# Row maxima later in the step, row maximum in two buffers, and the final normalization inside the last chunk

### What does this kernel compute?

```python
x   = layernorm(x + self_attention(x))           # 64 x 128 x 256, banded, 16 heads
x   = layernorm(x + differential_attention(x, ctx))
# soft mixture of experts, on x
logits   = einsum('bmd,dnp->bmnp', x, phi)        # 64 experts of 32 slots: 2048 columns
dispatch = softmax(logits, axis=0)                # over the batch of 64
combine  = softmax(logits.reshape(b, m, 2048), axis=-1)
slots = einsum('bmd,bmnp->bnpd', x, dispatch)
y     = einsum('bnpd,nde->bnpe', slots, W) + b
out   = einsum('bnpd,bmnp->bmd', y, combine)
x   = layernorm(x + out)                          # the final normalization
```

### What was edited?

The row maximum of a quad leaves `maxima` and runs later in VectorE's step, behind the first slot remainder. The running row maximum lives in two buffers, so that the new one is written straight into its place; negation and difference move to the next step. The final normalization, which ran after the loop, runs quad by quad inside the loop, one to three steps behind the accumulation of the last chunk: residual load, addition in two halves, squares, power, normalization in two halves, store. The loop has five more steps for it. The residual buffers lie on logits that are no longer read by then.

```diff
-        f_rowmax, f_newmax, f_rowdiff = (carve([B]) for _ in range(3))
-        f_chunkmax = carve([2, B])
+        f_rowdiff = carve([B])
+        f_chunkmax, f_rowmax = carve([2, B]), carve([2, B])
...
-        used[0] = ffn_start
-        res_ring = carve([4, Q4, D])
+        ring_start = ffn_start + NALL % RINGQ * Q4 * P
+        used[0] = ring_start
+        RES = 4
+        res_ring = carve([RES, Q4, D])
         norm_junk = carve([2, D])
-        n_rsum, n_total, n_negmean, n_squares, n_veps, n_rstd = (carve([B]) for _ in range(6))
-        assert used[0] <= ffn_start + RINGQ * Q4 * P
-        NORM_GROUP = 16
+        n_rsum, n_total, n_negmean, n_squares, n_veps, n_rstd = (carve([NQ, Q4]) for _ in range(6))
+        RES_SLOTS = -(-(used[0] - ring_start) // (Q4 * P))
+        RES_FREE = NALL - RINGQ + RES_SLOTS
+        assert NALL % RINGQ + RES_SLOTS <= RINGQ and RES_FREE + C_LAG < NALL - NQ + O_LAG
+        ADD_AT, SQUARE_AT, VAR_AT, NORM_AT, STORE_AT = (NALL - NQ + O_LAG + n for n in (1, 1, 2, 3, 4))
+        T_LAST = NQ + STORE_AT
+
+        def final_at(t, offset):
+
+            return t - offset if 0 <= t - offset < NQ else None
...
@@ SyncE, in the step loop @@
+                k = final_at(t, ADD_AT - 2)
+                if k is not None:
+                    if k == 0:
+                        sp.wait_ge(sig["f_combine"], RES_FREE)
+                        sp.wait_ge(sig["f_d_shifted"], RES_FREE)
+                    if k >= RES:
+                        sp.wait_ge(sig["f_added"], Q4 * (k - RES + 1))
+                    load_rows(k)
+                k = final_at(t, STORE_AT)
+                if k is not None:
+                    sp.wait_ge(sig["f_normed"], Q4 * (k + 1))
+                    sp.dma_start(out[k * Q4:(k + 1) * Q4].rearrange("b s d -> s b d"), acc[:, k * Q4:(k + 1) * Q4, 0:D]).then_inc(sig["out_stored"], DMA)
+
+            sp.wait_ge(sig["out_stored"], DMA * NQ)
...
@@ ScalarE @@
+            def squares_of(k):
+
+                act.wait_ge(sig["f_negmean"], k + 1)
+                for j in range(Q4):
+                    if Q4 * k + j > 1:
+                        act.wait_ge(sig["f_squares"], Q4 * k + j - 1)
+                    nc.scalar.activation(norm_junk[:, j % 2], acc[:, Q4 * k + j, 0:D], ACT.Square, bias=n_negmean[:, k, j:j + 1],
+                                         accum_out=n_squares[:, k, j:j + 1]).then_inc(sig["f_squares"], 1)
...
                     slots_hi(s, 1)
+                k = final_at(t, SQUARE_AT)
+                if k is not None:
+                    squares_of(k)
...
@@ VectorE @@
+            def row_maxima(l):
+
+                c, k = l // NQ, l % NQ
+                dve.wait_ge(sig["f_logits_read"], l + 1)
                 nc.vector.reduce_max(f_chunkmax[:, c % 2, k * Q4:(k + 1) * Q4], logits[:, l % RINGQ], AX.X).then_inc(sig["f_chunkmax"], 1)
...
                 dve.wait_ge(sig["f_chunkmax"], (c + 1) * NQ)
                 if c:
                     dve.wait_ge(sig["f_rowmax"], c)
-                    nc.vector.tensor_tensor(f_newmax, f_rowmax, f_chunkmax[:, c % 2], ALU.max).then_inc(sig["f_newmax"], 1)
+                    nc.vector.tensor_tensor(f_rowmax[:, c % 2], f_rowmax[:, (c - 1) % 2], f_chunkmax[:, c % 2], ALU.max).then_inc(sig["f_rowmax"], 1)
                 else:
-                    nc.vector.tensor_copy(f_newmax, f_chunkmax[:, c % 2]).then_inc(sig["f_newmax"], 1)
+                    nc.vector.tensor_copy(f_rowmax[:, 0], f_chunkmax[:, 0]).then_inc(sig["f_rowmax"], 1)
                 dve.wait_ge(sig["f_group_max"], (c + 1) * GROUPS)
                 if c >= 2:
                     dve.wait_ge(sig["f_d_shifted"], (c - 1) * NQ)
                 nc.vector.reduce_max(f_max[:, c % 2], f_group_max.rearrange("p j n -> p n j"), AX.X).then_inc(sig["f_max"], 1)
-                dve.wait_ge(sig["f_newmax"], c + 1)
+
+            def factor_differences(c):
...
-                nc.vector.tensor_copy(f_rowmax, f_newmax).then_inc(sig["f_rowmax"], 1)
...
+                    nc.vector.tensor_tensor(f_rowdiff, f_rowmax[:, (c - 1) % 2], f_rowmax[:, c % 2], ALU.subtract).then_inc(sig["f_rowdiff"], 1)
...
+            def row_scales(k):
+
+                dve.wait_ge(sig["f_acc"], Q4 * (NALL - NQ + k + 1))
+                rows = slice(Q4 * k, Q4 * (k + 1))
+                if k == 0:
+                    dve.wait_ge(sig["f_combine"], RES_FREE)
+                    dve.wait_ge(sig["f_d_shifted"], RES_FREE)
+                nc.vector.reciprocal(n_rsum[:, k], acc[:, rows, D:DA].rearrange("p b o -> p (b o)")).then_inc(sig["f_n_rsum"], 1)
+
+            def add_rows(k, half):
+
+                dve.wait_ge(sig["f_n_rsum"], k + 1)
+                dve.wait_ge(sig[f"f_res{k % RES}"], DMA * (k // RES + 1))
+                for j in (2 * half, 2 * half + 1):
+                    b = Q4 * k + j
+                    nc.vector.scalar_tensor_tensor(acc[:, b, 0:D], acc[:, b, 0:D], n_rsum[:, k, j:j + 1], res_ring[:, k % RES, j],
+                                                   ALU.mult, ALU.add, accum_out=n_total[:, k, j:j + 1]).then_inc(sig["f_added"], 1)
+
+            def means_of(k):
+
+                dve.wait_ge(sig["f_added"], Q4 * (k + 1))
+                nc.vector.tensor_scalar(n_negmean[:, k], n_total[:, k], -1.0 / D, None, ALU.mult).then_inc(sig["f_negmean"], 1)
+
+            def variance_of(k):
+
+                dve.wait_ge(sig["f_squares"], Q4 * (k + 1))
+                nc.vector.tensor_scalar(n_veps[:, k], n_squares[:, k], 1.0 / D, LN_EPS, ALU.mult, ALU.add).then_inc(sig["f_veps"], 1)
+
+            def normalise(k, half):
+
+                dve.wait_ge(sig["f_rstd"], k + 1)
+                for j in (2 * half, 2 * half + 1):
+                    b = Q4 * k + j
+                    nc.vector.tensor_scalar(acc[:, b, 0:D], acc[:, b, 0:D], n_negmean[:, k, j:j + 1], n_rstd[:, k, j:j + 1],
+                                            ALU.add, ALU.mult).then_inc(sig["f_normed"], 1)
...
                 between(t, l, e)
+                added, squared, normed = (final_at(t, at) for at in (ADD_AT, VAR_AT, NORM_AT))
+                if added is not None:
+                    row_scales(added)
+                    add_rows(added, 0)
                 if y is not None:
                     y_lo(y, 0)
                 if s is not None:
                     slots_lo(s, 0)
+                if added is not None:
+                    add_rows(added, 1)
+                    means_of(added)
+                if squared is not None:
+                    variance_of(squared)
+                if l is not None:
+                    row_maxima(l)
                 if o is not None:
                     for j in range(Q4):
                         accumulate(o, j)
+                if normed is not None:
+                    normalise(normed, 0)
...
                    slots_lo(s, 1)
+                if normed is not None:
+                    normalise(normed, 1)
...
@@ GpSimd, in the step loop @@
+                k = final_at(t, VAR_AT)
+                if k is not None:
+                    pool.wait_ge(sig["f_veps"], k + 1)
+                    pool.tensor_tensor(n_rstd[:, k], n_veps[:, k], n_half[:, 0:Q4], ALU.pow).then_inc(sig["f_rstd"], 1)
```

More of the change, by code:

```diff
@@ L232, in decoder_layer @@
             f_bias_psum f_bias_hi f_bias_lo f_pick f_ones f_phi_hi f_phi_lo f_w_hi f_w_lo
-            f_logits f_logits_read f_max4 f_chunkmax f_group_max f_max f_diff f_factor f_newmax f_neg f_rowdiff f_rowmax f_keep
+            f_logits f_logits_read f_max4 f_chunkmax f_group_max f_max f_diff f_factor f_neg f_rowdiff f_rowmax f_keep
             f_e_shifted f_e_exp f_e_added f_group_sum f_scaled f_sum f_rsum
@@ L433, in load_expert, with load_rows @@
                 sp.dma_start(f_w_stage[:, n % 2], w_ffn[n]).then_inc(sig[f"f_w_in{n % 2}"], DMA)
+            def load_rows(k):
+                sp.dma_start(res_ring[:, k % RES], scratch_x2[k * Q4:(k + 1) * Q4].rearrange("b s d -> s b d")).then_inc(sig[f"f_res{k % RES}"], DMA)
             load_xt(0)
@@ L440, in _ @@
             load_x(1)
-            for t in range(T_END):
+            for t in range(T_LAST):
                 s, l = quad_at(t, S_LAG), quad_at(t, 0)
@@ L968, in _ @@
                     nc.scalar.activation(logits[:, l % RINGQ], in4(b_logits[:, :]), COPY).then_inc(sig["f_logits_read"], 1)
[L970 to L976, removed]
         @block.vector
@@ L1241, in chunk_maxima @@
                 nc.vector.reduce_max(f_max[:, c % 2], f_group_max.rearrange("p j n -> p n j"), AX.X).then_inc(sig["f_max"], 1)
-                dve.wait_ge(sig["f_newmax"], c + 1)
+            def factor_differences(c):
+                dve.wait_ge(sig["f_rowmax"], c + 1)
                 if c >= 2:
                     dve.wait_ge(sig["f_combine"], (c - 1) * NQ)
-                nc.vector.tensor_scalar(f_neg[:, c % 2], f_newmax, -1.0, None, ALU.mult).then_inc(sig["f_neg"], 1)
```

(6 more changed lines are left out.)

### What does the profiler show before the change?

How to read it: one execution, slowest core, us unless ns; L and a number is a source line. 1 busy time by engine, 2 the same in 40 slices (tenths; PEclk the granted TensorE clock), 3 DMA queues, 4 the chain that set the end, 5 groups by cost and what they waited for, 6 DMA issues and landing times.

```text
span 4380.4 us, 152441 instructions
## 1 busy us (share of the span) xinstructions
PE 3814.0 (87%) x50434; PEld 3090.7 (71%) x50434; DVE 3463.9 (79%) x10770; ACT 3458.3 (79%) x11325; POOL 2522.3 (58%) x2126
## 2 busy tenths in 40 slices
PE   5888888888888888887489999999999999999982
PEld 3566666666666666664378888888888888888871
DVE  4777777777777777787478888888888888888866
ACT  4988888888888888897367777777777777777764
POOL 1344444444444444445477777777777777777741
PEclk9999999999999999998799999999999999999996
DMA  1222222222222222222444444444444444444324
GB/s 54 72 71 72 66 74 68 74 66 77 65 77 65 73 70 70 70 70 74 126 140 142 139 143 136 143 138 144 138 135 143 136 138 147 136 144 135 100 74 159
DMA packets 544477, 455.99 MB, mean 104 GB/s; under 512 B 45505, under 2 KB 535745, under 8 KB 544065
## 3 DMA queue, kind: packets, MB, share of 16 engines
q1 hardware_dynamic: 544064, 450.28, 33.4%
HBM read 391.38 MB, written 33.55 MB: 97 GB/s over the span
## 4 chain that ended last, share of the span: by engine, by line
PE 41%; ACT 19%; DVE 19%; issue 13%; POOL 3%; ACTq 2%; DVEq 1%; DMA 1%; SPq 1%; POOLq 0%
PE bank_score_b L678 10%; ACT arena L780 7%; PE bank_turn L705 6%; PE bank_score_a L691 5%; ACT arena L789 4%; PE bank_value L579 3%; DVE arena L1306 3%; PE bank_score_b L675 3%; PE bank_turn L490 2%; PE bank_score_s L523 2%; PE bank_score_s L730 2%; PE bank_turn L499 2%; PE bank_score_a L540 2%; DVE arena L1334 2%; ACT arena L968 2%
## 5 line engine op out<-in xcount | busy, mean ns | idle before, releaser
L678 PE MATMUL bank_score_b<-arena 128*128 128x256 f16 x6144 | 813.7, 273 | 0.0
L780 ACT ACTIVATE arena<-arena 128x128 f32<-128x128 f32 x2048 | 798.9, 409 | 1.5 <-DVE arena L1040 1.1
L1410 POOL TENSOR_TENSOR arena<-arena 128x512 f32<-128x512 f32 x256 | 266.3, 1040 | 801.1 <-DVE arena L1074 801.0
L678 PEld LDWEIGHTS bank_score_b<-arena 128*128 128x128 f16 x6144 | 601.7, 98 | 67.9
L1016 DVE TENSOR_TENSOR arena<-bank_turn,arena 128x256 f16<-128x256 f32 (+3 forms) x704 | 331.7, 493 | 218.9 <-ACT arena L768 218.3
L1306 DVE TENSOR_TENSOR arena<-bank_score_b,arena 128x512 f16<-128x512 f32 x512 | 352.0, 688 | 192.0 <-ACT arena L912 190.7
L912 ACT ACTIVATE arena<-bank_score_b 128x512 f16<-128x512 f32 x512 | 303.3, 592 | 244.5 <-PE bank_score_b L678 244.5
L768 ACT ACTIVATE arena<-bank_turn 128x256 f16<-128x256 f32 (+3 forms) x704 | 303.5, 444 | 219.0 <-PE bank_turn L490 120.8
L691 PE MATMUL bank_score_a<-arena 128*128 128x128 f16 x6144 | 428.8, 220 | 5.4 <-POOL arena L1483 3.0
L1476 POOL TENSOR_TENSOR arena<-arena 128x512 f32<-128x512 f32 x256 | 327.7, 1280 | 176.4 <-ACT arena L931 176.2
L705 PE MATMUL bank_turn<-arena 128*128 128x128 f16 x6144 | 391.3, 221 | 42.9 <-DVE arena L1218 26.6
(11 more groups left out here) (139 smaller groups left out, 11856.9 us busy)
## 6 DMA issues: line engine op xcount, KB each, us to landing
arena<-scratch_x2T SPq DMA_DIRECT2D x256, 512.0 KB, 4.7
arena<-scratch_x_parts SPq DMA_DIRECT2D x256, 512.0 KB, 3.9
arena<-in_mask_dram SPq DMA_DIRECT2D x256, 256.0 KB, 2.9
arena<-arena SPq DMA_DIRECT2D x1536, 16.0 KB, 1.8
arena<-in_x_dram SPq DMA_DIRECT2D x128, 128.0 KB, 2.7
arena<-in_w_ffn_dram SPq DMA_DIRECT2D x64, 256.0 KB, 4.2
arena<-in_ctx_dram SPq DMA_DIRECT2D x64, 128.0 KB, 2.6
scratch_x<-arena SPq DMA_DIRECT2D x64, 128.0 KB, 1.8
```

Of the source, the lines that this page charges most:

```text
L678: last = mm(dst, f_slT[:, y % 2, a, k, x_].rearrange("p b s -> p (b s)"), f_w[:, slot, p, k, x_, :], start=False, stop=k == DT - 1 and i == 2)
L780: last = nc.scalar.activation(c_prob[:, r, :], c_prob[:, r, :], ACT.Exp, bias=c_negmax[:, r:r + 1], scale=-1.0, accum_out=one(c_sum[:, st. ...
```

### How fast was the old version?

| what | value |
|---|---|
| measured, median of 3 | 4384.4 us |
| profiled execution, own time | 4382.24 us |
| its span | 4380.4 us |
| TensorE busy | 3814.0 us (87%) |
| VectorE busy | 3463.9 us (79%) |
| ScalarE busy | 3458.3 us (79%) |
| GpSimd busy | 2522.3 us (58%) |
| last accumulation of the step loop starts | 4300.95 us, takes 0.48 |
| power of 16 columns on GpSimd, in the tail | 2.95 us each, 4 of them |

### What was expected?

TensorE was taken to bound the kernel in the mixture of experts. From 4384 us, 38 for TensorE's wait and 49 for the tail (67 less 18 for moved work) were subtracted: 4297 us, range 4270 to 4327.

### Faster or slower?

The edit saved 1.6% of the run time.

The changed kernel takes 4314.6 us (median of 4 runs, 4310.05 to 4315.96), the kernel before 4383.1 us (4 runs): a ratio of 0.9838, 95% interval [0.9826, 0.9851], or 68.5 us less. The profiled execution has a span of 4314.2 us against 4380.4.

The account below looks back on a forecast made before the run.

Parts of the forecast that it names:

- the middle of the kernel: Mixture of experts: TensorE's 0.28 us wait a step for the y remainder, 65 us over about 230 steps; 60% goes, 38 us.
- The tail: After the last accumulation: TensorE idles 79 us; only the last quad's roughly 12 us stay, which removes 67 us.
- four squares: In the last quad's work left after the last accumulation: four squares, counted at 2.5 us of the roughly 12 us.
- the crowded step: The chunk step on VectorE: the change takes a copy and half of the row-maximum chain out; no separate size given.
- The work moved into the last chunk: Last 15 steps, 7.5 us each: final normalization adds 1.2 us a step, 18 us in all.
- The way to a slower kernel: Row maximum delays accumulation, second remainder and slot remainder by 0.4 us in 230 steps: 92 us, 4427 us; chance of slower 0.02.

### Why was the prediction right in direction and range, and where a step missed?

The kernel went from 4383 to 4314.6 us; 4297 had been forecast, with a range of 4270 to 4327. Two things make the gain. The larger is the middle of the kernel: the 14 middle chunks (passes over 128 slot columns each) went from 130.4 to 127.4 us, as VectorE does less in front of the remainder for which TensorE's expert products wait; in the profiled executions this part became 47.8 us shorter. The smaller is the final normalization of all quads but the last, which now runs inside the last chunk. The time behind the start of the last accumulation fell from 79.5 to 12.4 us, 67.1 us less, but the last chunk, from its first accumulation to that of its last quad, grew from 110.0 to 154.0 us and gave 44.0 of them back. With the final normalization moved and nothing else the kernel took 4358.7 us, 25.8 less than the kernel before along with it (4384.5).

- **The tail, forecast at 67 us less: right.** It was summed from instruction lengths of the kernel before for one quad instead of 16, and measured 67.1. The terms that the forecast lists add up to 10.7 to 11.2 us, and it rounded them to 12. Its four squares, put at 2.5 us, are 2.0 by the row it cites (508 ns each) and took 2.1. The changed kernel's tail takes 11.9 us from the end of the last accumulation.
- **The middle of the kernel, forecast at 38 us less: near in sum, in part by luck.** The forecast put it all to the wait of TensorE for the remainder of y, 0.28 us a step, of which 60%, 0.17 us, was to go. Moving the row maxima alone makes the ordinary steps as short as in the changed kernel, and that is 1.8 us a chunk of sixteen steps, 0.11 us a step. But the kernel then took 4365.6 us, since one step of each chunk kept a gap of 1.94 us on TensorE, and in the profiled execution ten of 14 chunks had a low clock behind it, 1.6 us each. The running row maximum in two buffers alone gave 1.2 us a chunk, all in that crowded step (9.89 to 8.48 us), no low clock, and 4360.4 us. The forecast named the crowded step but gave it no price; it holds 40% of the gain at full clock and makes up for what the ordinary steps fell short. Both edits together make 3.0 us in each of 14 chunks, 42 us, and 1.1 us in the fifteenth; the rest of the 47.8 us is three drops of the clock that the kernel before had and the changed one has not.
- **The work moved into the last chunk, forecast at 18 us: missed; it is 44.0 us.** This is the term that was mis-sized. The forecast added lengths that the operations had in a tail in which GpSimd and TensorE had little to do, and took the clock as given. With GpSimd's scaling and remainder of the dispatch weights cut to one column and unread products keeping TensorE busy, the last chunk grew by 18.1 us. That this is the amount forecast is partly luck, for it still holds nine pairs of normalizations that take 1.33 us instead of 0.72 beside GpSimd's subtraction of the maximum, which was left as it is. The other 26 us are two things that the sum did not hold. First, additions and normalizations have all tensors in SBUF and take longer while GpSimd works: 1.40 us instead of 0.48, and 1.68 for two instead of 0.72; 10.3 us at full clock, where the additions take about 0.7 and the pairs about 1.7 us. Second, TensorE's waits for a later VectorE, 30.4 us in 130, were followed by a granted clock of 0.71 to 0.85 in ten of the fifteen steps, with products at the 1.2 GHz level for part of them (six took 1.49 us instead of 0.82): 15.6 us. Adding 24 unread products a step held the clock at 1.0 and the kernel took 4297.7 us, 17 us less. With the GpSimd operations cut first, they are worth 17.9 us and the clock 8.0.
- **The way to a slower kernel, row maxima that delay the second remainder in each step by 0.4 us: did not come.** The steps of a chunk, the crowded one aside, vary between 7.4 and 8.5 us instead of 7.5 and 8.9, and a chunk is shorter by 1.8 us with that edit alone.

The Trainium skill, "SBUF — State Buffer", section "Who interferes with whom", says that VectorE and GpSimd share a pair of SBUF ports under an exclusive lock, taken when VectorE has two SBUF inputs against a GpSimd read or works in a two-port mode, and that whichever comes second waits for the whole instruction. By that rule an addition started just after GpSimd's operation waits for its end; the trace agrees, with the addition ending at 4218.9 us, 0.3 us after GpSimd's end at 4218.6, and with the accumulation from PSUM at 0.48 us beside GpSimd. A normalization has one tensor input in SBUF, so that by that rule it waits only in a two-port mode; in which mode it ran no run here shows. The Trainium skill, "TensorE: Matmul & The Clock Gate", section "What's actually happening", gives 1.2 GHz to an idle and 2.4 GHz to a busy engine. By that rule filling the gaps brings the time back; the run with added products agrees, with 15.6 us.

### What carries over to other kernels?

Work that is moved from a quiet tail beneath other engines must be priced by its length there, not by its length in the tail: look at what GpSimd does at those moments. A slot in the step where GpSimd waits may be better, as the short additions beside an idle GpSimd suggest, but no run here moved the operations. When a change lets TensorE wait more, count the clock as well: here it cost 15.6 of the 44.0 us. A crowded step that comes once in sixteen can be worth as much as a small gain in each step; list the steps of a period one by one before pricing an average.

### What was not expected of the hardware?

- Gaps of the same length had different effects: 1.93 us once a chunk was followed by a low clock in three of 14 chunks of the kernel before, 1.94 us in ten of 14 with only the row maxima moved, one profiled execution each. A forecast of the clock from the length of a gap alone would not have told these apart; why the second kernel is hit more often is left open.
- More instructions made the kernel faster: 384 more products in the last chunk, 17 us less.
- A copy of 64 columns took 1.14 us beside GpSimd, a negation of the same size 0.18 us just as GpSimd's operation began. In its step of 9.89 us this small copy was the longest operation on VectorE.
- GpSimd's power of 4 columns took 1.01 us inside the last chunk, that of 16 columns 2.95 us in the old tail; the whole path of the last quad fitted into 12.4 us.
